# Relative attention: in odd steps the pieces of the next and the last batch stand in the second half only

**Trace summary.** The page is one execution under the profiler, slowest core; times in us unless marked ns, Lnnn a source line. Parts: engine busy times, 40 slices in busy tenths (PEclk is TensorE's granted clock), DMA queues, the critical chain, the costliest instruction groups (busy, mean ns, idle before and its releaser), DMA issues.

```text
span 2338.5 us, 32447 instructions
## 1 busy us (share of the span) xinstructions
PE 1961.8 (84%) x11459; PEld 942.9 (40%) x11459; DVE 1694.5 (72%) x3680; ACT 1396.9 (60%) x1653; POOL 1151.5 (49%) x698
## 2 busy tenths in 40 slices
PE   6999999999999999960674699979898888989794
PEld 2334343434343343320453254545454444545452
DVE  4677777777778889789522478878787878887674
ACT  3886877777786768620332256666656565656662
POOL 0888887969697878760587022212122222212220
PEclk8999999999999999975688599999999999999996
DMA  4200101000101010103475399989989898989880
GB/s 105 80 25 20 34 19 34 20 27 18 34 21 34 21 29 20 29 19 76 102 153 99 125 318 338 304 283 278 304 259 307 253 317 258 332 251 301 274 263 9
DMA packets 157292, 338.81 MB, mean 145 GB/s; under 512 B 50471, under 2 KB 110157, under 8 KB 124365
## 3 DMA queue, kind: packets, MB, share of 16 engines
q1 hardware_dynamic: 130252, 195.97, 29.6%
q10 hardware_dynamic: 18432, 134.49, 16.8%
q0 software_dynamic: 8448, 6.30, 2.0%
HBM read 168.14 MB, written 150.21 MB: 136 GB/s over the span
## 4 chain that ended last, share of the span: by engine, by line
PE 19%; DVE 13%; DMA 9%; ACT 6%; issue 5%; POOL 2%; ACTq 0%; DVEq 0%; POOLq 0%
DMA shift_dram<-c_U 8%; PE ps L1468 5%; PE ps L1490 5%; PE ps L1506 3%; DVE space L1750 3%; ACT c_EX L1580 2%; ACT c_U L1568 2%; DVE space L1757 2%; POOL e_xg L964 1%; PE ps L1430 1%; PE ps L1478 1%; DVE c_KM L1652 1%; DMA acc_dram<-e_y,token 1%; DVE zeros L778 1%; POOL acc_dram L996 1%
## 5 line engine op out<-in xcount | busy, mean ns | idle before, releaser
L698 POOL TENSOR_TENSOR a_S<-a_S 128x1024 f32<-128x1024 f32 x256 | 486.3, 1933 | 217.6 <-ACT a_S L633 217.6
L1395 POOL TENSOR_SCALAR space<-space,c_MX 128x512 f32<-128x512 f32 x128 | 200.3, 1565 | 797.6 <-DVE c_MX L1750 797.6
L1750 DVE CUSTOM_DVE_ANT_0 space<-ps,c_SK 128x512 f32<-128x512 f32 x512 | 332.9, 688 | 130.3 <-PE ps L1478 128.5
L1568 ACT ACTIVATE c_U<-ps 128x512 f32<-128x512 f32 x512 | 278.0, 597 | 233.6 <-PE ps L1468 157.5
L451 DVE TENSOR_SCALAR a_S<-ps 128x1024 f32<-128x1024 f32 x256 | 301.0, 1217 | 151.3 <-PE ps L305 150.8
L1580 ACT ACTIVATE c_EX<-ps,eps_cols 128x1024 f32<-128x1024 f32 x256 | 285.0, 1113 | 175.5 <-PE ps L1490 162.6
L1468 PE MATMUL ps<-c_PM,c_QV 32*128 32x512 f32 x1024 | 331.7, 682 | 14.9 <-ACT c_U L1568 14.7
L1490 PE MATMUL ps<-ident,space 128*128 128x128 f32 x2048 | 289.1, 287 | 65.1 <-ACT c_EX L1580 33.9
L1478 PE MATMUL ps<-c_KM,c_QU 32*128 32x512 f32 x1024 | 332.0, 663 | 0.0
L1490 PEld LDWEIGHTS ps<-ident,space 128*128 128x128 f32 x2048 | 239.8, 147 | 219.4 <-issue 160.1
L703 POOL TENSOR_TENSOR a_W<-a_S 128x1024 f32<-128x1024 f32 x128 | 306.1, 2426 | 0.0
(11 more groups left out here) (235 smaller groups left out, 2620.8 us busy)
## 6 DMA issues: line engine op xcount, KB each, us to landing
shift_dram<-c_U ACTq DMA_DIRECT2D x128, 1026.0 KB, 8.3
c_SK<-shift_dram SPq DMA_DIRECT2D x128, 1024.0 KB, 9.0
a_RR<-a_RC SPq DMA_DIRECT2D x256, 64.0 KB, 2.0
e_W<-in_L_ffn_W SPq DMA_DIRECT2D x48, 256.0 KB, 3.3
j_A<-acc_dram SPq DMA_DIRECT2D x32, 256.0 KB, 9.6
acc_dram<-zeros SPq DMA_DIRECT2D x24, 256.0 KB, 3.6
a_QR<-a_R SPq DMA_DIRECT2D x192, 4.0 KB
a_KR<-a_R SPq DMA_DIRECT2D x192, 4.0 KB
```

The costliest lines, as they stand in the source:

```text
L698: e.tensor_tensor(w, w, w, ALU.mult).then_inc(d.squared, 1)
L1568: e.activation(c.U[:, i, n, 1:T + 1], c.u_ps[n % 2], ACT.Copy).then_inc(c.u_kept, 1)
L1750: e.tensor_tensor_reduce(c.TS[:, s, n, :], c.c_ps[n % 2], c.SK[:, w % NK, n, :], 1.0, -3.0e38, ALU.add, ALU.max, c.MX[:, s, n:n + 1]).then ...
```

**Old kernel.**

- time of the kernel, median of 3 (lowest to highest): 2330.78 us (2329.15 to 2341.64)
- time of the profiled execution: 2340.41 us
- its span: 2338.5 us
- granted TensorE clock, mean: 0.921 of full speed
- busy over the span: PE, VectorE, ScalarE, GpSimd: 84%, 72%, 60%, 49%
- PE waits for PE-side pieces' bank read by c_HD, 1400 to 2300 us: 21.1 us (xnt), 9.8 us (q, k)
- idle of VectorE before L1750, released by L1478, 1400 to 2300 us: 115.9 us

**Computes.**

```python
xn = layernorm(x) * ln_g + ln_b
q, k, v = heads(xn @ Wq + bq), heads(xn @ Wk + bk), heads(xn @ Wv + bv)
p = heads(pe @ Wp)
content = einsum('bihd,bjhd->bhij', q + u_bias, k)
pos = relative_shift(einsum('bihd,jhd->bhij', q + v_bias, p))
attn = softmax((content + pos) * scale)
x = layernorm(x + einsum('bhij,bjhd->bihd', attn, v) @ Wo + bo)
x = layernorm(x + two_expert_ffn(x))
```

**Modification.** In the odd steps of the plan the first half holds no piece, and the second half holds the piece of the next batch and then that of the last batch. The even steps stay as they were. The lists are the same on all engines. In the first half of an odd step stood, per batch: sum_dev (1), dev (3), xnt (5), q1 (7), k1 (9); the second half of the same steps has fexp, coef, o_dev, heads, y_dev.

```diff
         before[step] = []
         if step % H1 == H1 - 2 and b + 1 < B:
             before[step], starting = starting, []
-        half[step, 0] = [starting.pop(0)] if starting else []
-        half[step, 1] = [ending.pop(0)] if ending else []
+        begun, ended = [starting.pop(0)] if starting else [], [ending.pop(0)] if ending else []
+        if step % 2:
+            half[step, 0], half[step, 1] = [], begun + ended
+        else:
+            half[step, 0], half[step, 1] = begun, ended
         w = step - LEAD - 2
```

**After the run.** The edit hardly moved the run time (+0.45%).

The kernel takes 2342.11 us (median of 22 runs, 2335.86 to 2354.9) against 2331.22 us (2320.4 to 2349.37) for the kernel before: a ratio of 1.0045 (95% interval 1.0028 to 1.0062), so slower by less than half a per cent and clear of noise.

The account below looks back on a forecast made before the run. The prediction took a loop between TensorE and VectorE to bound steps 0 to 10 of a batch. A 7 us gain against a 10 us cost gave some 4 us slower: 2334 us, within 2316 to 2350 us.

Parts of the forecast that it names:

- a loss of some 4 us: Whole kernel: the predicted gains and costs sum to some 4 us slower, 2334 us; slower by over 0.5% had chance 0.24.
- being side by side: Step 7: q1 and heads on one bank; heads and transposes wait for VectorE's 1.5 us read of q1.
- About 1.5 us a batch, 10 us in all: Step 7: predicted cost of heads and transposes waiting behind q1's read, with the earlier start set against it.
- Most of this comes back at once: Before xnt: transposes need the subtraction anyway, so only about 0.5 us of the 4.2 us wait is gained.
- The gain of 7 us: Odd steps: 0.5 us each for steps 5 and 9, little for two ScalarE pieces; about 1 us a batch.
- The strongest way to the other side: TensorE's freed waits pull exponentials and positions ahead, winning half of 30.9 us, near 2318 us; over 0.5% faster: chance 0.20.

**Why the prediction was right, and which sizes were off.**

**Small and slower, for the reason given: right, and shown.** The forecast was a loss of some 4 us with a range of 2316 to 2350 us, and it gave the most weight, 0.56, to a change within 0.5%; the loss was 10.9 us, a ratio of 1.0045 (1.0028 to 1.0062), near the edge of that. The main cause of the measured outcome is that in step 7 of a batch q1 (a projection for the next batch) and heads (the transposes that begin the finish of the last one) now stand side by side on the one PSUM bank that all pieces share. With q1 alone put back into the first half the ratio was 0.9995 (0.9974 to 1.0017); with q1 alone moved, and the other four pieces left where they were, it was 1.0045 (1.0022 to 1.0067). The waits show how: the heads' transposes stand 1.5 us for VectorE's read of q1, 9.0 us in six batches, where they had no such wait before.

**Why being side by side costs: half right.** The prediction priced it by q1's read on VectorE, 1.5 us a batch. In the change that fits (7.70 us for the step instead of 6.28), but by luck: with the order turned round, heads first, whose read takes 0.69 us, the step still took 7.64 us. What costs is the turn-taking: matmul, read, matmul, read, with nothing to overlap, because by the kernel's waits the second matmul can't start until the bank is read, and VectorE, whose program has the second read next, stands until the second is made. At the full clock TensorE stands 1.50 us and VectorE 0.75 us in the change, and 0.89 us and 1.22 us in the other order; the sum is nearly the same. The mixes of the next step come behind that. With the two in different halves, heads first, the step was 6.53 us although q1 stood as late.

**"About 1.5 us a batch, 10 us in all": too small, 12.4 us were measured.** In the trace of the change six batches, not seven, pay 1.43 us each, 8.6 us, and the first batch, which has no heads in this step, adds 0.6 us by q1's late place alone. The other 3.2 us come from two batches where the step took 9.3 us because the granted clock was at its lower level. I had not thought of that, and how often it happens over many runs no trace here tells.

**"Most of this comes back at once": right.** Before, TensorE stood 30.9 us for the division of a pair of heads, ahead of xnt, q1 and k1. These waits are all gone, and the wait of the transposes for the subtraction on VectorE rose by 22.2 us, from 27.7 to 49.9. The release behind which TensorE had stood came, ahead of xnt, only 0.5 us after one that it needed next anyhow. The Trainium skill, "Perfetto Trace Analysis", section "Optimization Strategies", says of a TensorE that stands waiting to "optimize those engines that are blocking the critical path". No run here made VectorE faster, so that advice isn't tested; the 22.2 us show only that moving the waiter past one of VectorE's releases leaves it waiting for another.

**The gain of 7 us: the step that failed.** I counted 0.5 us a batch each for moving xnt (step 5) and k1 (step 9), and little for the two pieces of steps 1 and 3. Step 5 came out about as counted: with step 6 it gave back 4.5 us in the six middle batches of this trace and 1.2 to 3.3 us in the three other traces that hold the move. Step 9 went the other way: it takes 7.65 us instead of 6.70, and step 10 gives back only 0.66 us, so that each batch loses 0.3 us where 0.5 us were to be won. k1 in the second half is read, four instructions of 0.8 us on VectorE, so late that v, in the next step's first half, waits 1.1 us for it, six times. Steps 1 and 2 cost 5.4 us in the trace of the change, but only about 1 us with q1 put back, so I take no size from them. With q1 put back the four other moves together were worth nothing that can be measured (0.9995, 0.9974 to 1.0017), not 7 us; in the traces the steps other than 7 were together 4.7 us shorter than before with these four moves, and 4.8 us shorter without them. That, with the larger loss in step 7, is the way from the 4 us forecast to 10.9.

**The strongest way to the other side** was that TensorE's freed waits pull exponentials and positions ahead, to 2318 us. Nothing of it was seen: ScalarE waited 163.5 us for the transposes after the change and 151.1 us before it.

**What to carry to other kernels.**

A long wait in the profile is worth only the distance to the next release that the same engine needs: here the longest waits for one VectorE result ended 0.5 us after another result came, and taking away 25.1 of 30.9 us of them (the run with q1 alone put back) moved the time by nothing measurable. When several small jobs share one buffer between two engines, keep other work of both engines between two neighbours: a pair that stands side by side pays for the matmul and the read in turn, 1.4 us a pair here, whichever comes first. A plan should be judged by its worst pair, not by the sum of the waits that it removes.

**What the runs showed of the hardware.**

The granted clock fell in two of six step 7s of the change (q1 and heads side by side in the second half), though TensorE's wait of 1.50 us was the same in all. In the stretches of after (us, PE busy, PEld, VectorE, ScalarE, GpSimd, granted clock, DMA share, GB/s) the first pair is such a step, up to the start of the heads and from there on, the second pair is the step one batch later:

```profile
1700.30:1705.30 5.00, 3.53 (x18) 1.51 (x16) 4.02 (x11) 2.24 (x4) 3.23 (x5) 1.00 0.98 261
1705.30:1709.60 4.30, 4.26 (x21) 3.02 (x22) 1.88 (x4) 1.14 (x2) 0.00 (x0) 0.60 1.12 336
1828.10:1833.10 5.00, 3.52 (x18) 1.50 (x16) 4.00 (x11) 2.23 (x4) 3.23 (x5) 1.00 0.98 247
1833.10:1835.80 2.70, 2.68 (x21) 1.76 (x22) 1.90 (x5) 1.11 (x2) 0.00 (x0) 1.00 1.13 433
```

Up to the heads the two are alike. Then the same 21 matmul entries take 4.30 us at a mean granted clock of 0.60 and 2.70 us at 1.00, 1.6 us more. A mean of 0.60 is a stretch for the most part at the lower of the two levels, 1.2 GHz, and for the rest at 2.4 GHz: the eight transposes took 1.91 us here and 1.04 us there.

```profile
1706.21 1.91 PE L1493 MATMUL ps<-ident,space 128*128 128x128 f32 x8
...
1833.61 1.04 PE L1493 MATMUL ps<-ident,space 128*128 128x128 f32 x8
```

The Trainium skill, "TensorE: Matmul & The Clock Gate", section "What's actually happening", has the clock at one of these two levels, by how busy the engine was of late. The trace agrees on the two levels in these two durations. Why the same wait lowered the clock in some batches and not in the others, no run here shows. With q1 alone moved it fell in two of six again. Where TensorE did not stand 1.50 us in step 7, it fell in one of 24 (7.96 us, with q1 put back): in none of six with heads ahead of q1, where the wait was 0.89 us and all six steps took 7.64 to 7.71 us, none with the two in different halves, none in the kernel before. So the long wait goes with the fall, four of twelve against one of 24, but it is neither needed for it nor enough.
